# Second expert layer: the up weights are copied by ACT, and the row masks are computed behind the row ids

### What does this kernel compute?

```python
x = x + jnp.tanh(g_xattn[0]) * _L0_xattn_ref(_layernorm(x), ctx_1024, ...)
x = x + jnp.tanh(g_ffn[0])   * _L0_ffn_ref(_layernorm(x), ...)     # one expert per token
x = x + jnp.tanh(g_xattn[1]) * _L1_xattn_ref(_layernorm(x), ctx_1024, ...)
x = x + jnp.tanh(g_ffn[1])   * _L1_ffn_ref(_layernorm(x), ...)     # two experts per token

def _L1_ffn_ref(x, W1, b1, W2, b2, Wr, br):
    logits = xf @ Wr + br
    topv, _ = lax.top_k(logits, TOPK)                                # TOPK = 2
    weights = softmax(where(logits >= topv[:, 1:2], logits, -inf))
    h = gelu(einsum('td,edh->eth', xf, W1) + b1[:, None, :])         # 8 experts, 128 -> 512
    expert_out = einsum('eth,ehd->etd', h, W2) + b2[:, None, :]      # 512 -> 128
    return einsum('etd,te->td', expert_out, weights)
```

### What does the change do?

DVE no longer copies the up weights in the second expert layer; ACT does, as the first operation of each of its steps, ahead of C and G, with the same wait (U(t-2)). ACT therefore also reads the 39 expert numbers into registers, and waits once for the weights' load. DVE still reads the numbers, for the biases. `dve_pairs` is cut in two behind `exp_i`: the five operations of `mine` become `dve_pair_rows` and run behind the row ids. The first expert layer is as it was.

```diff
-        def dve_pairs(dve, link):
+        def dve_pairs(link):
             r, NS, NG = rout[1], LAYERS[1].slots, LAYERS[1].tiles
-            upto = spread(cums[:, 0, :], [P, NS, E], 1)
...
             nc.vector.tensor_scalar(exp_i[:, 0:NS], exp_f[0:1, :], E - 1.0, None, ALU.min).then_inc(r.experts, 1)
+        def dve_pair_rows(link):
+            NS = LAYERS[1].slots
+            upto = spread(cums[:, 0, :], [P, NS, E], 1)
             link(nc.vector.scalar_tensor_tensor(last_row[:, 0, :], exp_f[:, :], -1.0, kc("slot_number"),
...
             if L.n == 1:
-                dve_pairs(dve, link)
+                dve_pairs(link)
             dve.wait_ge(r.ids, 1)
...
             nc.vector.tensor_scalar(ids_get[:, 0:NG], ids_put[:, 0:NG], B * S - 1, None,
                                     ALU.bitwise_and).then_inc(r.rows, 1)
+            if L.n == 1:
+                dve_pair_rows(link)
...
         def act_experts(act, layer):
             f, L, NS = ffn[layer.n], layer, layer.slots
+            if L.n == 1:
+                act.wait_ge(rout[1].experts, 1)
+                numbers = expert_numbers(act, L)
+                act.wait_ge(ld.up1, 16)
             for t in range(NS + 3):
+                if L.n == 1 and live(t, 0, NS):
+                    if t >= 2:
+                        act.wait_ge(f.up, t - 1)
+                    nc.scalar.copy(w_slot[:, t % 2, 0:FFN], w_up[1][:, ds(numbers[t], 1), :]).then_inc(f.weights, 1)
                 if live(t, 0, L.tiles):
...
-            dve.wait_ge((ld.up0, ld.up1)[L.n], 16)
+            if L.n == 0:
+                dve.wait_ge(ld.up0, 16)
             width = w_up[L.n].shape[-1]
             for t in range(NS + 3):
-                if live(t, 0, NS):
+                if L.n == 0 and live(t, 0, NS):
                     i, q = t, t % 2
```

### What did one profiled run look like?

How to read it: one execution, slowest core, us unless ns; L and a number is a source line. 1 busy time by engine, 2 the same in 40 slices (tenths; PEclk the granted TensorE clock), 3 DMA queues, 4 the chain that set the end, 5 groups by cost and what they waited for, 6 DMA issues and landing times. The chain is left out here.

```text
span 443.5 us, 9187 instructions
## 1 busy us (share of the span) xinstructions
PE 334.0 (75%) x3039; PEld 280.6 (63%) x3039; DVE 287.5 (65%) x789; ACT 188.1 (42%) x487; POOL 202.6 (46%) x224
## 2 busy tenths in 40 slices
PE   2969999735998899479999999344589776879500
PEld 1547888625998899256667776223589666879500
DVE  1569999763545454567999997684257454468533
ACT  3566776541322223136787876150223222233131
POOL 0365877607366673373232520025703655655520
PEclk9999999965999999959999999555869897989855
DMA  6792000101011110590000000001100111111161
GB/s 216 294 361 62 19 24 21 30 8 41 25 43 41 43 44 26 178 313 9 13 16 14 14 21 14 13 1 29 53 9 19 41 44 37 41 38 37 43 213 72
DMA packets 18911, 28.61 MB, mean 65 GB/s; under 512 B 4125, under 2 KB 11089, under 8 KB 18737
## 3 DMA queue, kind: packets, MB, share of 16 engines
q1 hardware_dynamic: 14625, 19.75, 13.5%
q0 software_dynamic: 3520, 7.22, 5.4%
q10 hardware_dynamic: 720, 1.05, 0.7%
HBM read 21.25 MB, written 6.75 MB: 63 GB/s over the span
## 5 line engine op out<-in xcount | busy, mean ns | idle before, releaser
L1256 PE MATMUL ps<-w_down,work 128*128 x496 | 69.9, 288 | 0.4 <-DVE temp L1328 0.3
L1247 PE MATMUL ps<-mats,score_mat 128*128 x312 | 49.9, 312 | 20.7 <-DVE score_mat L1296 10.3
L1256 PEld LDWEIGHTS ps<-w_down,work 128*128 128x128 f32 x496 | 64.8, 204 | 0.8 <-issue 0.8
L1247 PEld LDWEIGHTS ps<-mats,score_mat 128*128 128x128 f32 x312 | 45.3, 223 | 23.2 <-issue 23.2
L1193 POOL DMA_INDIRECT y_scratch<-temp,ids_put x32 | 31.4, 982 | 44.3 <-DVE temp L1328 37.9
L1247 PE MATMUL ps<-xg_t,score_mat 128*128 128x128 f32 x368 | 48.2, 287 | 3.6 <-DVE score_mat L1296 2.9
L1247 PEld LDWEIGHTS ps<-xg_t,score_mat 128*128 128x128 f32 x368 | 45.7, 202 | 4.9 <-ACT xg_t L1268 4.5
L1311 DVE TENSOR_TENSOR work<-ps,b_up 128x512 f32<-128x512 f32 x39 | 26.8, 686 | 19.9 <-PE ps L1247 14.1
L1184 POOL DMA_INDIRECT base<-xn_scratch,ids_get x32 | 31.5, 985 | 17.1 <-issue 9.4
L1305 DVE TENSOR_TENSOR work<-ps,work 128x512 f32<-128x512 f32 x23 | 15.9, 691 | 35.3 <-PE ps L1247 11.7
L1268 ACT COPY mats<-ps 128x128 f32<-128x128 f32 x32 | 8.4, 264 | 70.8 <-PE ps L1236 42.1
(11 more groups left out here) (215 smaller groups left out, 730.2 us busy)
## 6 DMA issues: line engine op xcount, KB each, us to landing
shared<-in_w SPq DMA_DIRECT2D x1, 4096.0 KB, 19.1
xn_scratch<-xo SPq DMA_DIRECT2D x32, 64.0 KB, 1.7
shared<-in_w SPq DMA_DIRECT2D x1, 2048.0 KB, 10.4
base<-y_scratch SPq DMA_DIRECT2D x6, 256.0 KB, 3.9
res<-in_x SPq DMA_DIRECT2D x1, 1024.0 KB, 7.0
k_sb<-in_const SPq DMA_DIRECT2D x1, 628.5 KB, 8.1
wkv_sb<-in_wkv SPq DMA_DIRECT2D x1, 512.0 KB, 3.6
b_down<-in_b SPq DMA_DIRECT2D x1, 512.0 KB, 9.3
```

The source lines that it names most:

```text
L1247: last = nc.tensor.matmul(bank[:, c % 4 * P:(c % 4 + 1) * P], w_slot[:, q, c * P:(c + 1) * P], moved, start=True, stop=True)
L1256: last = nc.tensor.matmul(down_bank(q), hid_t[:, i % RING, c, :], w_down[:, ds(numbers[i], 1), c, :], start=(c == 0), stop=(c == 3))
```

### What were the times without the change?

| | us |
|---|---|
| median of three executions | 448.09 |
| their range | 446.7 to 451.83 |
| the profiled execution, its own time | 445.35 |
| its span, first to last instruction | 443.5 |
| second experts within it, first transposition to last down projection | 305.9 to 416.9 |

### What did the forecast say?

PE was taken to need 1.90 us per smooth step, with the change's worth mainly in PE's stops. Gains of 1.35 + 4.0 + 1.25 + 1.0 = 7.6 us took the 448.09 us median to 440.5, range 434.3 to 449.

### Faster or slower?

Change in run time: -0.6%.

The changed kernel takes 445.57 us (median of 20 runs, 441.75 to 450.07); the kernel before, on the same chip, 447.60 us (20 runs, 444.86 to 451.83). The ratio is 0.994, with a 95% interval of 0.9915 to 0.9965. Gained were 2.0 us by the medians and 2.7 by the ratio (interval 1.6 to 3.8), where 7.6 were forecast. A ratio is taken from the executions that lie within 1.5% of the fastest of their kernel, so it can differ from that of the medians. The time lies inside the range of 434.3 to 449.0, but the forecast case, faster by over 1%, did not come; the rival "the start alone gains" (446.7) is the nearest.

The account below looks back on a forecast made before the run.

Parts of the forecast that it names:

- the forecast case: Shortened stops of PE in the second experts make the kernel faster by over 1%, below 443.6 us; chance 0.54.
- the start alone gains: Rival: late signals tied to time or POOL's transfers, so only the start's 1.35 us remains, 446.7 us; chance 0.22.
- Ids ahead of the masks: At the stage's start, reading ids before the row masks brings gathers and first up projection 1.35 us earlier.
- Number loads on ACT: At the start, ACT's expert-number loads run beside PE's in 3.3 us, so the first weight copies are in time.
- Weight copies on ACT, smooth steps at 0: In steps without a stop, ACT's copy of about 0.63 us is hidden within PE's 1.90 us: gain 0.
- ACT becomes the bound: Rival: ACT's work sets a step of 1.9 us or more, giving 447 to 448 us; chance 0.08.
- The change does not touch it: In PE's stops, its signals reach other engines about 3 us late, for an unknown reason the change leaves alone.
- the terms of 4.0, 1.25 and 1.0 us: Gains from four stops ended by weight copies, from five other stops, and from less PE time at 1.2 GHz.
- the clock's term: Up to 395 us, shorter stops leave out some of PE's 1.2 GHz stretches: 1.0 us, bounds 0 and 3.4.
- a late signal costs what stands behind it: Argument against the start-only rival: in PE's stops, the queue behind the late signal counts, and it gets shorter.
- The Trainium skill's rule: VectorE two-port copies and GpSimd exclude each other; 39 copies would cost POOL up to 16.8 us; POOL rival's chance 0.05.

Follow-up runs that it names:

- e1_ids_first: Kernel before with only the row masks moved behind the row ids, DVE still copying the weights: 447.13 us, ratio 1.0017.
- e3_after_put_sp: Changed kernel with the 32 scatters as plain DMAs on SP's queue to fixed rows, sorting back left out: 422.34 us, ratio 0.9453.
- e2_act_copies: Kernel before with only the weight copies moved to ACT, row masks still ahead of the ids: 446.70 us, ratio 1.0015.
- e10_after_tiny_copy: Changed kernel with each of ACT's 39 weight copies cut to 16 of 512 columns: 445.44 us, ratio 0.9960 to the kernel before.
- e5_after_paced: Changed kernel with gathers 4 to 15 also waiting until tile t-4 is turned: 434.50 us, ratio 0.9745 to the kernel before.
- e15_after_again: The changed kernel itself, run and traced again: 445.43 us beside 447.17 for the kernel before.
- e18_short_pause: Changed kernel with gathers 4 to 15 paced and a short 16-column POOL operation behind each of 18 scatters: 429.85 us, ratio 0.9618.

### Why was the prediction right or wrong, step by step?

*Ids ahead of the masks* (1.35 us forecast): right as far as the start goes. 1.40 us for the first gather and 1.54 for U(0), as the rows of the start show. That the masks are hidden was right too. But the traces don't show that these 1.54 us reach the end: at the last down projection they are gone (116.9 against 116.8 us from `exp_i`, and 118.1 in the second trace).

*Number loads on ACT* (loads side by side, about 3.3 us): right. 306.88 - 303.53 = 3.35 us from the end of `exp_i` to the first copy, and the copy is done 0.3 us ahead of the first transposition. I had this as a place where nothing might be gained; e1_ids_first shows that the start gains nothing unless the copies leave DVE.

*Weight copies on ACT, smooth steps at 0*: right for the steps up to 395 us, wrong for the tail (below). A copy takes 614 ns (forecast 632), and in e3_after_put_sp PE runs without a break for 52 us with it. "ACT becomes the bound" didn't come.

*"The change does not touch it"*: this is the step that failed, and with it the terms of 4.0, 1.25 and 1.0 us. I took the late signal as given from outside, at a fixed time, so that whatever stands behind it counts in full. It isn't at a fixed time. It belongs to a ring of POOL's DMAs, Y and the sum, in which POOL's six DMAs and the 1.63 us behind Y set the period, 10.34 us before, 10.39 after, 10.40 without any copy. W had been the last to arrive at U, and was not in the ring. The chain behind the signal shortened by 1.05 us as worked out (0.98), and the idle time did not: 22.5 us ahead of U against 20.7 (23.6 in the second trace of the changed kernel). Nor did the clock's term come: by the windows PE ran at 1.2 GHz for 0.54 x 38 + 0.20 x 52 = 30.9 us, where it was 31.8. So of these three terms, 6.25 us in all, the traces show next to nothing.

*Start alone gains*, the rival whose number came nearest, had the right mechanism in it: it said that if the late signals were tied to POOL's transfers, a PE that is ahead would meet the next one deeper in the work. I gave it 0.22 and its counter-argument, "a late signal costs what stands behind it", more weight. The evidence against that argument was there: a gather takes POOL 0.97 us, and with a scatter and two gaps of 0.30 us a pair makes 2.57 us, more than the 1.90 us of a step, so POOL had to be in whatever set the pace from 343 to 395 us. That its 446.7 us is so near the 445.57 measured is in part luck, since the traces have the gain behind the stage and not from the start. That the time lies in my own range is luck too: the range reached up to 449 for the rivals' sake.

*The Trainium skill's rule* on VectorE copies and GpSimd ("SBUF — State Buffer", section "Who interferes with whom") would have given back up to 16.8 us. With the copies off DVE, the gathers' mean goes from 985 to 964 ns, and with a DVE copy of 16 columns it is 962; 32 x 0.02 = 0.7 us. In the trace of before the copies lie over POOL's indirect DMAs for 5.9 us in all, and the 11 gathers with more than 0.1 us of copy in them take 1029 ns in the mean where the others take 962; some are not longer at all (947 ns with a copy of 419 ns inside). So at most a small part of that cost shows here.

*The tail.* Where I had nothing, 0.22 us a slot went. Behind 395 us nearly only scatters are left. Before, POOL issues each as its sum comes; three of them later it is 410.89 - 405.51 = 5.38 us:

```profile
405.51 0.97 POOL L1193 DMA_INDIRECT y_scratch<-temp,ids_put  x1 [0.84 <-DVE temp L1328]
...
410.89 0.96 POOL L1193 DMA_INDIRECT y_scratch<-temp,ids_put  x1 [0.82 <-DVE temp L1328]
```

In the changed kernel they come in threes, 410.85 - 404.80 = 6.05 us:

```profile
404.80 0.97 POOL L1198 DMA_INDIRECT y_scratch<-temp,ids_put  x1 [2.47 <-DVE temp L1342]
406.14 0.97 POOL L1198 DMA_INDIRECT y_scratch<-temp,ids_put  x1 [0.37 <-issue]
407.50 0.97 POOL L1198 DMA_INDIRECT y_scratch<-temp,ids_put  x1 [0.38 <-issue]
410.85 0.97 POOL L1198 DMA_INDIRECT y_scratch<-temp,ids_put  x1 [2.39 <-DVE temp L1342]
```

From the twelfth last scatter to the third last it is 419.60 - 401.36 = 18.24 us against 416.26 - 400.03 = 16.23, so 2.0 us go here. It takes the full copy on ACT: the scatters come in threes in the second trace of the changed kernel and in e2_act_copies too, and evenly in every kernel whose weight copies stand on DVE or are tiny. In e10_after_tiny_copy, the changed kernel but for the copy's length, they come as before, 409.34 - 403.98 = 5.36 us for three:

```profile
403.98 0.97 POOL L1198 DMA_INDIRECT y_scratch<-temp,ids_put  x1 [0.92 <-DVE temp L1342]
...
409.34 0.97 POOL L1198 DMA_INDIRECT y_scratch<-temp,ids_put  x1 [0.82 <-DVE temp L1342]
```

The full copy isn't enough, though: e5_after_paced has it and has them evenly spaced. What else decides isn't shown, and e10_after_tiny_copy as a whole is no faster than the changed kernel.

*What stays open.* The runs show that back-to-back indirect DMAs on POOL and PE's late signals go together, that the signals are on time with pauses between the DMAs, and that another kind of work on POOL does no harm. By what path they are held isn't shown. A hint is in the semaphore updates: in the burst of before five signals of PE arrive from 370.21 to 370.46 us, and the 16 increments that tell of a DMA's landing from 370.27 to 370.57; in the changed kernel it is 373.66 to 373.91 and 373.69 to 373.99. Behind the long burst of e3_after_put_sp the signals come 2.0 us later than the last such increment, so landing alone doesn't explain it. That SP's plain DMAs are free of it fits what the Trainium skill says in "DMA: Bandwidth & Descriptors", section "SWDGE vs HWDGE vs iDMA": those are made into descriptors by hardware, GpSimd's by its own cores; whether that is the reason, no run here tells. Nor do the rows tell why the change is worth 3.6 to 3.7 us by the medians where the scatters are on SP or the gathers paced, and about 2 in the kernel as it is, where the stage from `exp_i` on is no shorter in the traces and only the wait behind the last scatter is.

### What carries over to other kernels?

When an engine waits for something that the profile calls "remote" or "issue", ask what all engines do up to the moment at which it comes, before you price what stands behind it: if the same engine has just ended a burst each time, the wait may be part of a ring, and only what is in the ring is worth shortening. The quickest test is to make the suspected work nearly free (a copy of 16 columns): if the time stays, so will it with any better place for that work. And a queue that runs ahead as far as its buffers allow isn't harmless: here, letting 12 gathers wait a little longer is worth 6 to 7 us in the kernel before (438.14 beside 444.95, ratio 0.9862) and about 9 in the changed one (ratios 0.9745 and 0.994), some three times the change that this study is about.

### What did the runs show of the hardware?

- While POOL issues indirect DMAs 0.30 us apart, signals of PE come so late that PE stands for up to 9.4 us (e15_after_again; 15.0 us with 20 in a row), and then several at once. In e5_after_paced the trace's semaphore updates show six of PE in 0.35 us, 1.3 us behind the end of such a burst:

```
U 350.31  D 350.40  T 350.44  U 350.53  D 350.62  T 350.66
```

- With 0.75 us between scatter and gather in each pair the clock stays at 1.00 and no U waits behind a late signal; with 0.49 us (e18_short_pause) the stops are back, 13.8 us ahead of U at a clock of 0.95; with 0.30 (e5_after_paced) it is 15.1 us at 0.90.
- An indirect DMA of 128 rows of 512 bytes takes POOL 0.95 to 1.0 us in most cases (the gathers of before 0.94 to 1.21), so a gather and a scatter make 2.57 us with their gaps, more than the 1.9 us step of PE that they serve. With indirect DMAs for both, POOL is the bound that lies behind the stops.
- Number loads (39 numbers in two loads) took ACT 3.35 us beside PE's; on DVE they took 3.20.
